# Two attention layers with a mixture of experts: the router's two-source operations on GpSimd in place of VectorE

**Trace summary.** How to read it: one execution, slowest core, us unless ns; L and a number is a source line. 1 busy time by engine, 2 the same in 40 slices (tenths; PEclk the granted TensorE clock), 3 DMA queues, 4 the chain that set the end, 5 groups by cost and what they waited for, 6 DMA issues and landing times. The chain is left out here.

```text
span 1751.4 us, 41475 instructions
## 1 busy us (share of the span) xinstructions
PE 1499.4 (86%) x15371; PEld 1077.6 (62%) x15371; DVE 1147.0 (65%) x3643; ACT 821.3 (47%) x1907; POOL 865.7 (49%) x824
## 2 busy tenths in 40 slices
PE   0739999999999599999966379998998998829997
PEld 0316877787777266666643147776776776617776
DVE  4728787887776355555527357788887888635663
ACT  3316666666665222222202246665665665514442
POOL 1336777877777000000003437776776777733332
PEclk9969999999999699999987679999998999959999
DMA  7655544544541221222216465555555555044440
GB/s 225 211 112 105 107 101 97 111 108 100 100 93 35 55 68 60 60 63 73 68 55 183 136 115 122 116 108 96 119 111 94 108 103 89 22 131 141 138 152 18
DMA packets 221671, 180.00 MB, mean 103 GB/s; under 512 B 70186, under 2 KB 215023, under 8 KB 221480
## 3 DMA queue, kind: packets, MB, share of 16 engines
q1 hardware_dynamic: 215848, 167.69, 40.9%
q0 software_dynamic: 5632, 9.78, 1.8%
HBM read 95.86 MB, written 48.49 MB: 82 GB/s over the span
## 5 line engine op out<-in xcount | busy, mean ns | idle before, releaser
L1072 ACT ACTIVATE probs_a<-bank 125x448 f32<-125x448 f32 x768 | 384.9, 541 | 20.0 <-PE bank L919 9.1
L739 POOL TENSOR_TENSOR probs_a<-probs_a,keep_a 125x448 int32<-125x448 int32 x256 | 285.8, 1133 | 137.7 <-ACT probs_a L1072 137.4
L739 POOL TENSOR_TENSOR probs_a<-probs_a,mask_keep 125x448 int32<-125x448 int32 x256 | 285.2, 1137 | 99.2 <-ACT probs_a L1072 99.1
L1286 DVE CUSTOM_DVE_ANT_0 masked_scores_a<-bank,mask_add_a 112x375 bf16<-112x375 f32 x512 | 264.0, 541 | 83.7 <-PE bank L890 83.4
L890 PE MATMUL bank<-k_stack_a,q_stack_a 96*128 96x375 f16 x1024 | 294.0, 328 | 18.9 <-DVE row_max_a L1286 15.1
L1286 DVE CUSTOM_DVE_ANT_0 masked_scores_a<-bank,mask_add 112x375 bf16<-112x375 f32 x512 | 260.2, 545 | 71.5 <-PE bank L890 68.0
L919 PE MATMUL bank<-q_stack_a,k_stack_a 97*128 97x224 f16 x1536 | 253.1, 259 | 6.5 <-DMA q_stack_a<-max_t_a 5.6
L919 PEld LDWEIGHTS bank<-q_stack_a,k_stack_a 97*128 97x128 f16 x1536 | 146.6, 98 | 66.2 <-DMA q_stack_a<-max_t_a 6.2
L1637 PE MATMUL bank<-h0h_f,ffn_w 128*128 128x448 f16 x512 | 180.5, 352 | 0.0
L1637 PE MATMUL bank<-h0l_f,ffn_w 128*128 128x448 f16 x512 | 180.4, 352 | 0.0
L1476 POOL DMA_DIRECT2D x_after_ffn<-y_f x8 | 5.9, 738 | 333.0 <-DVE y_f L1523 333.0
(11 more groups left out here) (206 smaller groups left out, 3273.2 us busy)
## 6 DMA issues: line engine op xcount, KB each, us to landing
k_stack_a<-k_high_a SPq DMA_DIRECT2D x256, 96.0 KB, 4.0
ctx_in_a<-in_ctx_dram SPq DMA_DIRECT2D x64, 375.0 KB, 3.5
w_in_e<-in_L_ffn_W_dram SPq DMA_DIRECT2D x16, 1024.0 KB, 7.8
k_stack_a<-k_low_a SPq DMA_DIRECT2D x128, 96.0 KB, 4.0
q_stack_a<-q_split SPq DMA_DIRECT2D x128, 84.0 KB, 3.4
x_and_bias<-xb_q SPq DMA_DIRECT2D x16, 448.0 KB, 4.6
q_split<-high_q SPq DMA_DIRECT2D x32, 224.0 KB, 3.7
x_sum_a<-x_and_bias SPq DMA_DIRECT2D x64, 112.0 KB, 6.3
```

The costliest lines, as they stand in the source:

```text
L739: pool.tensor_tensor(bits, bits, cols, ALU.mult).then_inc(masked, 1)
L1072: act.activation(probs[:, i, :], score_bank[i % 3][0:CK, 0:GT], ACT.Exp, scale=DK ** -0.5).then_inc(exped, 1)
L1286: dve.tensor_tensor_reduce(masked_scores[:, use_of[x.value, h] % 3, :], bank_of(x, h)[0:S, 0:S2], mask_add[x.four][:, 0:S2], 1.0, -LARGEST ...
```

**Old kernel.**

- time, median of 3 runs: 1771.89 us (1766.18 to 1776.18)
- profiled execution, its own time: 1753.07 us
- its span in the profile: 1751.4 us
- mean granted TensorE clock: 0.939
- busy over the span: PE, DVE, ACT, POOL: 86%, 65%, 47%, 49%
- second attention layer: about 1000 to 1550 us of the span
- the router's nine operations of VectorE with busy time over 2 us, 950 to 1500 us: 66.3 us in sum

**Reference program.**

```python
xf = layernorm(x).reshape(3584, 256)
probs = softmax(xf @ Wr)                      # 3584 x 8
eidx = argmax(probs); p_tok = probs[eidx]     # first maximum
rank = number of earlier tokens with the same expert
keep = rank < 448                             # capacity
# a kept token goes to row rank of expert eidx, its output is scaled by p_tok
```

**Modification.** Every router operation that combines two tables, or scales one, moves from VectorE to GpSimd; the reductions and the reciprocal stay on VectorE, which has one or two of them after row 8, one after row 9 and one after row 10. GpSimd does its share at the end of each step, behind the context's low parts. Three fused operations become two each, so nine become twelve, and `number` holds the expert's number times the capacity. The counting on TensorE, and its copy on ScalarE, come one step later. In ScalarE's `power_up` and `keep_routes` only the semaphores' names change otherwise.

```diff
@@ names of the steps @@
-ROUTE = ("top", "shifted", "marked", "first", "chosen", "counted", "powers", "inverse", "weight", "carried", "picked",
-         "rank", "over", "place", "put")
+REDUCED = ("top", "first", "counted", "powers", "inverse", "rank")
+COMBINED = ("shifted", "hit", "marked", "apart", "chosen", "weight", "carried", "picked", "over", "place", "limited", "put")
...
         def routes(step):
 
             return sum(1 for s in range(7, step + 1)
-                       if s - 7 < B or s - 8 < B or (0 <= s - 12 < B and (s - 12) % G == 1))
-
...
@@ new on GpSimd @@
+            def mark(quad):
+                pool.wait_ge(reduced, reduced_at(quad, "top"))
+                wait(pool, powered, quad)
+                pool.tensor_tensor(shifted[:, :, :], logits[quad % 2][:, :, :], wide(top), ALU.subtract).then_inc(combined, 1)
+                pool.wait_ge(combined, combined_at(quad, "shifted"))
+                pool.tensor_scalar(hit[:, :, :], shifted[:, :, :], 0.0, None, ALU.is_equal).then_inc(combined, 1)
+                pool.wait_ge(combined, combined_at(quad, "hit"))
+                pool.tensor_tensor(marked[:, :, :], hit[:, :, :], number[:, :, :], ALU.mult).then_inc(combined, 1)
+
+            def choose(quad):
+                pool.wait_ge(reduced, reduced_at(quad, "first"))
+                wait(pool, routes_made, routes(G * quad + 10) if quad else 0)
+                pool.tensor_tensor(hit[:, :, :], number[:, :, :], wide(first), ALU.subtract).then_inc(combined, 1)
+                pool.wait_ge(combined, combined_at(quad, "apart"))
+                pool.tensor_scalar(chosen[:, :, :], hit[:, :, :], 0.0, None, ALU.is_equal).then_inc(combined, 1)
+
+            def pick(quad):
+                slots = slice(G * (quad % 3), G * (quad % 3) + G)
+                pool.wait_ge(reduced, reduced_at(quad, "inverse"))
+                pool.tensor_scalar(sent_rows[:, slots, D], chance[:, :], m["gate"][0:S, 3:4], W_SCALE ** -2,
+                                   ALU.mult, ALU.mult).then_inc(combined, 1)
+                pool.wait_ge(routes_kept, routes(G * quad + 14))
+                pool.tensor_tensor(carried[:, :], carried[:, :], counted[:, :], ALU.add).then_inc(combined, 1)
+                pool.tensor_tensor(picked[:, :, :], ranks[:, :, :], chosen[:, :, :], ALU.mult).then_inc(combined, 1)
+
+            def place_rows(quad):
+                pool.wait_ge(reduced, reduced_at(quad, "rank"))
+                pool.tensor_scalar(over[:, :], rank[:, :], float(CAP), float(2 * E * CAP), ALU.is_ge,
+                                   ALU.mult).then_inc(combined, 1)
+                pool.tensor_tensor(place[:, :], first[:, :], rank[:, :], ALU.add).then_inc(combined, 1)
+                pool.wait_ge(combined, combined_at(quad, "place"))
+                pool.tensor_tensor(place[:, :], place[:, :], over[:, :], ALU.add).then_inc(combined, 1)
+                pool.wait_ge(combined, combined_at(quad, "limited"))
+                pool.tensor_scalar(put[quad % 3][:, :], place[:, :], float(E * CAP), None, ALU.add).then_inc(combined, 1)
 
-                    t, w = s.back(14), s.back(16)
-                    if t.exists(B) and t.four == 0:
+                    t, w = s.back(12), s.back(16)
+                    if t.exists(B):
+                        (mark, choose, pick, place_rows)[t.four](t.quad)
+                    if t.exists(B) and t.four == 2:
                         number_tokens(t.quad)
                     if w.exists(B):
@@ TensorE, route_products (ScalarE, keep_routes, alike) @@
-                counts = t.exists(B) and t.four == 1
+                counts = t.exists(B) and t.four == 2
...
-                    pe.wait_ge(routed, routed_at(t.quad, "chosen"))
+                    pe.wait_ge(combined, combined_at(t.quad, "chosen"))
@@ VectorE @@
-                    dve.memset(number[:, :, n], float(n - E))
+                    dve.memset(number[:, :, n], float((n - E) * CAP))
...
-            def choose(quad, part):
-
-                if part == 0:
-                    dve.wait_ge(routes_kept, routes(G * quad + 11))
-                    dve.tensor_reduce(top[:, :], logits[quad % 2][:, :, :], AX.X, ALU.max).then_inc(routed, 1)
-                if part == 1:
-                    dve.wait_ge(routed, routed_at(quad, "top"))
-                    wait(dve, powered, quad)
-                    dve.tensor_tensor(shifted[:, :, :], logits[quad % 2][:, :, :], wide(top), ALU.subtract).then_inc(routed, 1)
-                if part == 2:
-                    dve.wait_ge(routed, routed_at(quad, "shifted"))
-                    dve.scalar_tensor_tensor(out=marked[:, :, :], in0=shifted[:, :, :], scalar=0.0, in1=number[:, :, :],
-                                             op0=ALU.is_equal, op1=ALU.mult).then_inc(routed, 1)
-                if part == 3:
-                    dve.wait_ge(routed, routed_at(quad, "marked"))
-                    dve.tensor_reduce(first[:, :], marked[:, :, :], AX.X, ALU.min).then_inc(routed, 1)
-
-            def count(quad, part):
-
-                if part == 0:
-                    dve.wait_ge(routed, routed_at(quad, "first"))
-                    wait(dve, routes_made, routes(G * quad + 9) if quad else 0)
-                    dve.tensor_tensor(chosen[:, :, :], number[:, :, :], wide(first), ALU.is_equal).then_inc(routed, 1)
-                if part == 1:
-                    dve.wait_ge(routed, routed_at(quad, "chosen"))
-                    dve.tensor_reduce(counted[:, :], chosen[:, :, :].rearrange("s b e -> s e b"), AX.X,
-                                      ALU.add).then_inc(routed, 1)
-                if part == 2:
-                    dve.wait_ge(powered, quad + 1)
-                    dve.tensor_reduce(chance[:, :], power[:, :, :], AX.X, ALU.add).then_inc(routed, 1)
-                if part == 3:
-                    dve.wait_ge(routed, routed_at(quad, "powers"))
-                    dve.reciprocal(chance[:, :], chance[:, :]).then_inc(routed, 1)
-
-            def order(quad, part):
-
-                if part == 0:
-                    dve.wait_ge(routed, routed_at(quad, "inverse"))
-                    slots = slice(G * (quad % 3), G * (quad % 3) + G)
-                    dve.tensor_scalar(sent_rows[:, slots, D], chance[:, :], m["gate"][0:S, 3:4], W_SCALE ** -2,
-                                      ALU.mult, ALU.mult).then_inc(routed, 1)
-                if part == 1:
-                    dve.wait_ge(routes_kept, routes(G * quad + 13))
-                    dve.tensor_tensor(carried[:, :], carried[:, :], counted[:, :], ALU.add).then_inc(routed, 1)
-                if part == 2:
-                    dve.tensor_tensor(picked[:, :, :], ranks[:, :, :], chosen[:, :, :], ALU.mult).then_inc(routed, 1)
-                if part == 3:
-                    dve.wait_ge(routed, routed_at(quad, "picked"))
-                    dve.tensor_reduce(rank[:, :], picked[:, :, :], AX.X, ALU.add).then_inc(routed, 1)
-
-            def place_rows(quad, part):
-
-                if part == 0:
-                    dve.wait_ge(routed, routed_at(quad, "rank"))
-                    dve.tensor_scalar(over[:, :], rank[:, :], float(CAP), float(2 * E * CAP), ALU.is_ge,
-                                      ALU.mult).then_inc(routed, 1)
-                if part == 1:
-                    dve.scalar_tensor_tensor(out=place[:, :], in0=first[:, :], scalar=float(CAP), in1=rank[:, :],
-                                             op0=ALU.mult, op1=ALU.add).then_inc(routed, 1)
-                if part == 2:
-                    dve.wait_ge(routed, routed_at(quad, "place"))
-                    dve.scalar_tensor_tensor(out=put[quad % 3][:, :], in0=place[:, :], scalar=float(E * CAP), in1=over[:, :],
-                                             op0=ALU.add, op1=ALU.add).then_inc(routed, 1)
-
-            def route(t, part):
-                if layer and t.exists(B):
-                    (choose, count, order, place_rows)[t.four](t.quad, part)
+            def find_top(quad):
+                dve.wait_ge(routes_kept, routes(G * quad + 11))
+                dve.tensor_reduce(top[:, :], logits[quad % 2][:, :, :], AX.X, ALU.max).then_inc(reduced, 1)
+
+            def find_first(quad):
+                dve.wait_ge(combined, combined_at(quad, "marked"))
+                dve.tensor_reduce(first[:, :], marked[:, :, :], AX.X, ALU.min).then_inc(reduced, 1)
+
+            def count(quad):
+                dve.wait_ge(combined, combined_at(quad, "chosen"))
+                dve.tensor_reduce(counted[:, :], chosen[:, :, :].rearrange("s b e -> s e b"), AX.X,
+                                  ALU.add).then_inc(reduced, 1)
+
+            def sum_powers(quad):
+                dve.wait_ge(powered, quad + 1)
+                dve.tensor_reduce(chance[:, :], power[:, :, :], AX.X, ALU.add).then_inc(reduced, 1)
+
+            def invert_powers(quad):
+                dve.wait_ge(reduced, reduced_at(quad, "powers"))
```

(64 more changed lines are left out.)

**Effect.** Change in run time: -2.4%.

| | before | after |
|---|---|---|
| time, median | 1770.4 us (1766.2 to 1776.2, 4 runs) | 1727.9 us (1726.0 to 1731.6, 4 runs) |
| ratio to before, 95% interval | | 0.976 (0.9727 to 0.9794) |
| profiled execution, its own time | 1753.1 us | 1726.0 us |
| its span in the profile | 1751.4 us | 1724.3 us |

The kernel is 42.5 us faster; 1748 us was forecast, with 1735 as the lower bound. The two profiled executions are only 27 us apart: the one of before was 17 us faster than the median of its kernel, and the forecast rested on it. In 29 further executions of the kernel before, the fastest took 1762.4 us.

The account below looks back on a forecast made before the run. TensorE was taken to set the pace in the second attention layer, held up by VectorE; 22 plus some 9 us idle, less a quarter and 1 or 2 us for the tail, made about 23 us faster: 1748 us, between 1735 and 1763.

Parts of the forecast that it names:

- TensorE is held up by VectorE's row maxima: Second attention layer: TensorE busy 232.5 of 255 us, with 22.1 us of the gap waiting for VectorE's row maxima.
- VectorE is slow because it waits for GpSimd's masks: Router in the second attention layer: marking takes 2327 ns, a reduction 174, read as VectorE waiting for GpSimd's mask operations.
- The 66 us of such operations: Router operations the change takes off VectorE: about 66 us, nearly 2.6 us of each step's roughly 16.
- GpSimd has room: At each step's end three moved operations add at most 1.7 us, fitting GpSimd's idle time of about 4 us.
- the way named to a slower kernel: GpSimd's chains run late, masks follow ScalarE, TensorE's weighing waits 1.5 us in 24 steps: 1795 us; chance of slower 0.04.
- 31 us of idle TensorE: Second attention layer: 22 us idle in a 255 us stretch plus some 9 us from steps before and behind it.
- The quarter taken off it for new waits: A quarter of the 31 us idle TensorE, deducted for waits that appear behind the closed ones.
- The tail costs 1 or 2 us: Second layer's tail: the longer chain there was charged 1 or 2 us.

**Why the forecast had the direction and the cause, but half the size.**

The main cause of the 42.5 us is that the router's small operations no longer wait on VectorE for GpSimd's masks. That wait had left TensorE idle for about 31 us, and behind such gaps its clock had fallen to half. With nine two-table operations a quad, whose results nobody reads, added on VectorE to the changed kernel, the time returned to 1766.7 us; with as many reductions instead it stayed at 1726.4; and with GpSimd's masks cut to one column of each head the old router ran at 1723.2 us.

**TensorE is held up by VectorE's row maxima: right.** In the 23 steps of the second attention layer in which the router runs, TensorE was idle for 33.2 us in a usual execution before and for 2.5 us after. From 1140 to 1540 us of each execution its waits for row maxima fell from 31.4 us to 0.9.

**VectorE is slow because it waits for GpSimd's masks: right.** Marking 112x32 elements took 2.33 us beside full masks and 0.18 us beside short ones; in the two profiles of the kernel before, ahead of the layer's tail, each of the router's operations of 0.4 us or more ended within 0.06 us of a mask's end. The Trainium skill has this rule on "SBUF — State Buffer", section "Who interferes with whom": a VectorE instruction with two inputs in SBUF contends with a GpSimd instruction that reads SBUF, over ports that only one of them can hold at a time; operations of the tensor-scalar kind can contend too, while reductions don't on this chip. By that rule the marking (2.33 us), `over` (one table, tensor-scalar, 1.0 us) and the reductions (0.17 to 0.20 us) fall on the sides that the traces show. Its other clause, that whoever issues first has the ports, is not settled here: `place` is recorded 0.08 us ahead of the first of two masks and outlasted both, but GpSimd's `root`, the power on 112x1, was still running when it began. The 66 us of such operations are 12.5 us a quad, so 3.1 us a step and not the 2.6 that the prediction named; that figure entered no sum.

**GpSimd has room: right.** The twelve operations took 0.20 to 0.31 us each, below the 0.56 us allowed for, and TensorE's only wait for a mask from 1140 to 1540 us was one of 0.7 us, as before. That its chains would run late and cost 1.5 us in each of 24 steps, the way named to a slower kernel, didn't happen. (Those 36 us would also have made 1808 us, not the 1795 that were named.)

**31 us of idle TensorE: right, 30.7 us were won back. The quarter taken off it for new waits: wrong, none appeared in these steps.** That is 8 us too few. (The sum was also not carried through exactly: 31 less a quarter and 1 or 2 us is about 22, and 1748 is 24 below the median of 1772.)

**The step that failed: only idle time was summed, so what the slower clock cost was put at nothing, and the sum was taken from the timed median as if the profiled execution were that median.** Over the 23 steps a usual execution of before and one of after compare so:

| 23 steps | before | after | difference |
|---|---|---|---|
| length | 391.7 us | 334.5 us | 57.2 |
| TensorE idle | 33.2 | 2.5 | 30.7 |
| TensorE busy, same instructions | 358.5 | 332.0 | 26.5 |
| at granted clock 0.50 | 47.8 | 0 | 47.8 |

The same matmuls were busy for 26.5 us longer before. In the 47.8 us at half clock TensorE was busy for about 44.6; half of that, 22.3 us, is an estimate of what the clock took. What made the other 4 us or so is not shown. The profile that the forecast rested on was an unusual execution: 1753 us, with only 13.7 us at half clock, where 29 further ones took 1762 to 1777 us at a mean clock of 0.927 to 0.936. Two signs of it stood ahead of the forecast: that execution lay 19 us below the median of the three times then known, and the clock of its stretch was 0.98, not 1.00. The Trainium skill says on "TensorE: Matmul & The Clock Gate", section "A second HAM failure mode: psum-queue depth-cycling", that short and frequent pauses between groups of matmuls can make the clock swing, at a cost in throughput. The traces agree: TensorE's gaps ahead of the falls were 0.6 to 1.4 us long, and the falls took 47.8 us.

**The tail costs 1 or 2 us: wrong, 8 to 10.** From the last copy of heads to the end of the program it is 219.6 us before (1550.5 to 1770.1) and 229.2 after (1495.1 to 1724.3). 8.8 us of the difference lie ahead of the experts' first load of rows, which is issued 30.5 us behind the last copy before and 39.3 us after. Behind the last batches GpSimd has the router's operations and the sends, about 1 us each, in one queue. TensorE's wait of 7.3 us for the choice is made there, where two such waits made 2.7 us before:

```profile
PE bank L915 <- POOL chosen_a L784: 7.3, 1, 7.3
```

The sum closes: 57.2 less 9.6 in the tail, less 1.8 because the stretch began 1.8 us later, is the 45.8 us between the spans 1770.1 and 1724.3.

How much the later counting and how much the sends have in the tail was not tried, nor why a gap is followed by a fall in one execution and not in the next.

**What to carry to other kernels.**

When a tiny operation on VectorE takes as long as a large one on GpSimd and ends with it, look at its kind before counting operations: move it to the engine that it waits for, or give it a form that doesn't wait. Here reductions didn't wait; having one source alone was not enough. When gaps in TensorE's work are closed, look at the granted clock behind each gap, since what the clock lost comes back too, here about 22 us (the estimate above) beside 31 us of idle time. And before a sum is taken from a profile, compare that execution's own time with the median: 19 us of difference was the first thing to explain.

**What the runs showed of the hardware.**

- A waiting operation on VectorE can outlast two operations of GpSimd. Ahead of the layer's tail, `marked`, `carried` and `place` began 0.03 to 0.11 us before the first of two masks, while GpSimd's `root` was still running, and took 2.3 us, two masks of 1.13 us. Operations that began inside a mask waited for that one alone: `over`, `put` and `picked` took about 1.0 us. A second mask directly behind the first did not change that: one `put`, near the end of the layer in the profile that the forecast was read from, began inside such a mask and took 0.98 us. The masks took 1.12 to 1.15 us throughout; GpSimd shows no wait in turn.
- Not only operations with two tables wait. `over`, one table of 112x4 with constants, took 1.0 us beside full masks and 0.16 us beside short ones, while the one on 112x1 (`spread`) took 0.15 us, although GpSimd was busy as it began in 30 of 32 cases.
- The clock fell although no gap of TensorE was long. Ten of the eleven falls in the usual execution of before began in the second of two gaps of 1.0 to 1.2 us each, or up to 1.4 us behind it; such a pair made 2.2 to 2.3 us of idle time. In that execution all ten such pairs had a fall; in the one that the forecast was read from, three of ten.
